# Group-norm statistics three units ahead of the convolution, and x and the result laid out by chunk in DRAM

### What does this kernel compute?

```python
def _gn(v, G=32, eps=1e-5):
    g = v.reshape(B_, H_, W_, G, C_ // G)
    m = jnp.mean(g, axis=(1, 2, 4), keepdims=True)
    s = jnp.var(g, axis=(1, 2, 4), keepdims=True)
    return ((g - m) / jnp.sqrt(s + eps)).reshape(v.shape)

def _L0_conv_ref(x, kernel, alpha, bias):
    conv = lax.conv_general_dilated(x, rhs, window_strides=(1, 1), padding='SAME', ..., feature_group_count=ch)
    gate = conv * alpha[0, 0] + bias[0, 0]
    return gate * x + x

x = x + _L0_conv_ref(_gn(x), L0_conv_kernel, L0_conv_alpha, L0_conv_bias)
```

### What was edited?

VectorE takes all 16 statistics of unit u + 3 inside unit u, three, two, three, three, two and three after the six gates; before, it took nine of them there and the other seven one unit later. The subtraction of the mean and the squares move from behind the fourth gate to behind the second, and the root's correction from behind the sixth to behind the fifth. TensorE averages the means of unit u + 2 around its second pair of unit u (before: around the fifth), and the squares of unit u + 2 around the fifth (before: around the first pair of the following unit). The loop is preceded by all 16 statistics of unit 2 instead of nine. In DRAM, x and the result go from (unit, partition, chunk, elements) to (unit, chunk, partition, elements), so that a transfer's 128 rows follow each other.

```diff
                 sp.dma_start(x[:, slot, jobs].rearrange("p n b j -> p (n b j)"),
-                             x_in[u, :, c, :]).then_inc(x_loaded[slot][c], 16)
+                             x_in[u, c]).then_inc(x_loaded[slot][c], 16)
...
-                sp.dma_start(out[u, :, c, :],
+                sp.dma_start(out[u, c],
                              x[:, slot, jobs].rearrange("p n b j -> p (n b j)")
...
-            statistics(2, range(0, 9))
+            statistics(2, range(UNIT_IMAGES))
 
             for u in range(UNITS):
                 near, far = u + 2, u + 3
                 gate(u, 0)
-                if near < UNITS:
-                    statistics(near, range(9, 12))
+                if far < UNITS:
+                    statistics(far, range(0, 3))
                 gate(u, 1)
-                if near < UNITS:
-                    statistics(near, range(12, 16))
-                gate(u, 2)
-                if far < UNITS:
-                    statistics(far, range(0, 2))
-                gate(u, 3)
                 if near < UNITS:
                     subtract_mean(near)
                     square_offsets(near)
                     sum_squares(near)
+                if far < UNITS:
+                    statistics(far, range(3, 5))
+                gate(u, 2)
+                if far < UNITS:
+                    statistics(far, range(5, 8))
+                gate(u, 3)
+                if far < UNITS:
+                    statistics(far, range(8, 11))
                 gate(u, 4)
-                if far < UNITS:
-                    statistics(far, range(2, 5))
-                gate(u, 5)
-                if far < UNITS:
-                    statistics(far, range(5, 9))
                 if near < UNITS:
                     invert_root(near)
                     newton_product(near)
                     newton_correction(near)
                     correct_rstd(near)
                     find_shift(near)
+                if far < UNITS:
+                    statistics(far, range(11, 13))
+                gate(u, 5)
+                if far < UNITS:
+                    statistics(far, range(13, 16))
...
             for u in range(UNITS):
                 for p in range(PAIRS):
-                    if 2 <= u + 1 < UNITS and p == 0:
-                        average_squares(u + 1, 0)
+                    if u + 2 < UNITS and p == 1:
+                        average_means(u + 2, 0)
                     if u + 2 < UNITS and p == 4:
-                        average_means(u + 2, 0)
+                        average_squares(u + 2, 0)
                     convolve(u * PAIRS + p)
-                    if 2 <= u + 1 < UNITS and p == 0:
-                        average_squares(u + 1, 1)
+                    if u + 2 < UNITS and p == 1:
+                        average_means(u + 2, 1)
                     if u + 2 < UNITS and p == 4:
-                        average_means(u + 2, 1)
+                        average_squares(u + 2, 1)
```

More of the change, by code:

```diff
@@ L500, in _lay_out_x @@
                 result[:, :, half * HALF + k, job] = a.transpose(3, 0, 1, 2)
-    return result.reshape(UNITS, P, CHUNKS, CHUNK_JOBS * JOB)
+    result = result.reshape(UNITS, P, CHUNKS, CHUNK_JOBS * JOB)
+    return np.ascontiguousarray(result.transpose(0, 2, 1, 3))
 def _lay_out_taps(kernel):
@@ L547, in _restore @@
     import numpy as np
+    out = out.transpose(0, 2, 1, 3)
     a = out[:, FIRST:FIRST + MAIN_TOTAL].reshape(GROUPS, UNITS_PER_GROUP, 2, COLS, ROWS, JOBS, UNIT_IMAGES, PATCHES)
@@ L577 @@
            for n, a in arrays.items()]
-    shape = (UNITS, P, CHUNKS, CHUNK_JOBS * JOB)
+    shape = (UNITS, CHUNKS, P, CHUNK_JOBS * JOB)
     out = nc.dram_tensor("out", shape, mybir.dt.float32, kind="ExternalOutput").ap()
```

### What does the profiler show before the change?

How to read it: one execution, slowest core, us unless ns; L and a number is a source line. 1 busy time by engine, 2 the same in 40 slices (tenths; PEclk the granted TensorE clock), 3 DMA queues, 4 the chain that set the end, 5 groups by cost and what they waited for, 6 DMA issues and landing times.

```text
span 1093.0 us, 32329 instructions
## 1 busy us (share of the span) xinstructions
PE 950.8 (87%) x13824; PEld 660.2 (60%) x13824; DVE 940.9 (86%) x1989; ACT 659.1 (60%) x1186; POOL 805.5 (74%) x388
## 2 busy tenths in 40 slices
PE   0889889889889889889889889889889889899897
PEld 0556656566656566556566566656566566666564
DVE  5798898898898898898898898898898898898873
ACT  3565665665765665765665765665755655755661
POOL 0377777777777777777777777777777777777787
PEclk9999999999999999999999999999999999999999
DMA  9599999999999999999999999999999999999744
GB/s 356 215 348 351 339 346 340 344 345 348 344 346 339 348 344 347 342 344 343 348 344 347 344 343 337 350 353 337 350 338 339 348 353 340 344 345 336 278 170 203
DMA packets 60624, 362.73 MB, mean 332 GB/s; under 512 B 7105, under 2 KB 11329, under 8 KB 60481
## 3 DMA queue, kind: packets, MB, share of 16 engines
q1 hardware_dynamic: 60480, 360.67, 90.4%
HBM read 184.49 MB, written 176.16 MB: 330 GB/s over the span
## 4 chain that ended last, share of the span: by engine, by line
DVE 51%; PE 34%; issue 14%; DMA 1%; DVEq 0%; SPq 0%; POOLq 0%; POOL 0%; ACT 0%
DVE moments L228 33%; PE conv L378 31%; DVE t L284 13%; PE averages L345 3%; DVE scratch L261 1%; DVE scratch L266 1%; DVE rstd L271 1%; DVE rstd_raw L257 1%; DMA x<-x_in 1%; DVEq L283 0%; DVE shift L276 0%; POOLq L57 0%; POOL x L462 0%; SPq L123 0%; DVE square_sum L252 0%
## 5 line engine op out<-in xcount | busy, mean ns | idle before, releaser
L462 POOL TENSOR_TENSOR x<-x,t 128x896 f32<-128x896 f32 x384 | 805.3, 2097 | 283.0 <-DVE t L284 282.9
L378 PE MATMUL conv<-g,weights 64*64 64x448 f32 (+1 forms) x12288 | 938.2, 450 | 18.8 <-DVE t L284 18.8
L378 PEld LDWEIGHTS conv<-g,weights 64*64 64x64 f32 x12288 | 631.2, 133 | 277.3 <-issue 114.1
L199 ACT ACTIVATE g<-x,shift,rstd 128x336 f32<-128x336 f32 x1024 | 580.8, 661 | 161.5 <-DVE shift L276 161.5
L284 DVE SCALAR_TENSOR_TENSOR t<-conv,bias_plus_one,g 128x896 f32<-128x896 f32 x384 | 439.5, 1145 | 118.9 <-PE conv L378 118.9
L228 DVE BATCH_NORM_STATS2 moments<-x 128x6 f32<-128x336 f32 x1024 | 447.7, 496 | 4.2 <-DMA x<-x_in 4.2
L192 ACT ACTIVATE std<-averages,eps 128x16 f32<-128x16 f32 x64 | 17.6, 275 | 235.5 <-PE averages L345 235.5
L345 PE MATMUL averages<-moments,matrices 64*64 64x16 f32 x1024 | 49.6, 209 | 113.9 <-DVE moments L228 113.7
L345 PEld LDWEIGHTS averages<-moments,matrices 64*64 64x64 f32 x1024 | 45.3, 136 | 144.6 <-DVE moments L228 121.0
L186 ACT ACTIVATE weights<-taps,tap_scale 128x504 f32<-128x504 f32 x96 | 61.4, 705 | 0.0
L345 PEld LDWEIGHTS averages<-square_sum,matrices 64*64 64x64 f32 x512 | 40.4, 133 | 2.9 <-DVE square_sum L252 2.0
(11 more groups left out here) (10 smaller groups left out, 5.9 us busy)
## 6 DMA issues: line engine op xcount, KB each, us to landing
x<-x_in SPq DMA_DIRECT2D x192, 896.0 KB, 7.9
out<-x SPq DMA_DIRECT2D x192, 896.0 KB, 4.9
taps<-taps_in SPq DMA_DIRECT2D x32, 252.0 KB, 8.0
matrices<-matrices_in SPq DMA_DIRECT2D x1, 64.0 KB, 4.1
masks<-masks_in SPq DMA_DIRECT2D x1, 1.5 KB, 3.9
alpha<-alpha_in SPq DMA_DIRECT2D x1, 0.5 KB, 4.2
bias<-bias_in SPq DMA_DIRECT2D x1, 0.5 KB, 5.1
```

The lines of the kernel that those rows point to most:

```text
L199: last = nc.scalar.activation(g[:, u % G_SLOTS, :, b, 1:1 + PATCHES], x[:, u % X_SLOTS, :, b, :], ACT.Identity, scale=rstd[:, u % 2, b:b + ...
L378: return nc.tensor.matmul(conv[pair % PSUM_PAIRS][into * HALF:(into + 1) * HALF, j, :, first:last], weights[inputs, u // UNITS_PER_GROUP % ...
L462: nc.gpsimd.tensor_tensor(xp, xp, tp, ALU.add).then_inc(pair_added, 1)
```

### How fast was the old version?

| what | value |
|---|---|
| time, median of 3 runs | 1094.95 us (1094.72 to 1095.02) |
| profiled execution: its own time | 1094.77 us |
| profiled execution: span in the trace | 1093.0 us |
| TensorE matmuls busy | 950.8 us (87%) |
| VectorE busy | 940.9 us (86%) |
| GpSimd busy | 805.5 us (74%) |
| ScalarE busy | 659.1 us (60%) |
| x loads, result stores | 192 + 192 transfers of 896 KB |
| transfer queue q1, share of 16 engines | 90.4% |
| chain that ended last | VectorE 51%, TensorE 34%, issue 14%, DMA 1% |
| mean granted TensorE clock | 0.998 |

### Did it help?

Slower: a run takes 22.5% more time than it did.

The changed kernel takes 1341.62 us (median of 4 runs, 1336.34 to 1344.86) against 1094.84 us before: 1.2253 times as long, with a 95% interval of 1.2203 to 1.2303.

What follows compares the result with a forecast made beforehand. No engine was saturated before; after, VectorE's 14.83 us of work plus a 2.85 us wait make 17.68 us a unit, 1.23 more than 16.45, 75 us in 61 units: 1171 us, from 1148 to 1190.

Steps and rivals of the forecast that it cites:

- The stall: TensorE ahead of its second pair, asking for the averages: stands for one gate and three statistics, 2.30 us.
- The step that failed: VectorE, its queue emptied while TensorE stands: waits for the averages and a whole pair, 2.85 us a unit, nothing overlapping.
- The sum: Steady unit: 14.83 us of VectorE's work plus 2.85 is 17.68, 1.23 over 16.45; 75 us in 61 units.
- Start and end: Seven statistics added ahead of the loop, first unit without a wait, last without statistics: nearly cancel.
- The layout: Contiguous DRAM layout: bytes and rows of one partition unchanged, loads not what the loop waits for; given nothing.
- The other side: TensorE reaching its second pair after the statistics are done: idle 1.62 us gone from 61 units, about 996 us; faster 0.05.

### Why was the prediction wrong: the way right, one term far too small?

**The main cause.** The changed kernel lost 246.8 us. In each unit the stall of TensorE for the statistics grew from 1.41 to 3.27 us and left VectorE with nothing to do, and in or shortly behind each of these longer stalls but one TensorE's granted clock fell from 2.4 GHz to 1.2. The stall itself is worth about a third: with useless matmuls in the wait, so that the convolution stood as long as in the changed kernel but TensorE was not idle, the kernel took 1181.64 us at a mean granted clock of 0.998, 87.3 us over the kernel before. The other 160.0 us, up to 1341.62, are the clock, which the wait brought down to a mean of 0.847.

**The stall: right in kind, too short in size.** The prediction held that TensorE now asks for the averages of the means one step after the pair which VectorE must still gate ahead of the last three statistics, and so stands for a gate and three statistics, 2.30 us. The trace shows 3.27 us: when TensorE stops, VectorE has two other statistics ahead of that gate, and the gate begins 0.83 us later. No run has a wait of 2.30 us, so whether the clock would have stayed up behind a wait of the forecast length is not shown. The prediction also held that VectorE, its queue emptied, then waits for the averages and a whole pair; its idle time does stand there and almost nowhere else. With the averages of the means asked for one pair later and all else as changed, the wait was 0.83 us and the kernel took 1027.01 us, 67.3 us less than before the change.

**The step that failed: "VectorE, which has then emptied its queue, must wait for the averages and a whole pair: 510.33 - 507.48 = 2.85 us".** That duration was taken from the kernel before, where TensorE resumed from a wait of 1.41 us with its clock at 1.00. Behind a wait of 3.27 us the same averages and pair ran at 0.50, 1.2 GHz instead of 2.4, and VectorE stood 5.34 us, and 0.33 us more ahead of the next gate. The prediction priced the wait and took the rate of the work behind it as given. At full clock the term was right: with the wait filled with matmuls VectorE's idle time is 2.91 us, and in one early unit of the changed kernel, in which the clock did not fall, it is the same 2.91 us.

**The sum.** The prediction had 17.68 us for a unit, 75 us more in 61 units, and 1171 us in all (1094.95 and 75 make 1170). At full clock the unit takes 17.78 us (wait filled) and 17.77 us (the early unit), and the kernel with the wait filled, 1181.64 us, lies within the stated 1148 to 1190. With the clock falling the unit takes 20.48: 14.81 of VectorE's work, 5.34 and 0.33. That is 4.03 us more than 16.45; over 60 units the trace has 3.97 us more on average, 238.0 us, and with the start and the end the two traced executions differ by 243.7 us.

The Trainium skill (TensorE: Matmul & The Clock Gate, HAM oscillation — how this bites in real kernels) describes such a fall of the clock for a kernel that waits for transfers: where TensorE idles long enough between bursts, it is throttled again and each burst begins slow. The trace agrees for the unit looked at: 0.50 in the 1-us windows behind the 3.27 us stall, 1.00 ahead of it.

**Start and end: nearly right.** The prediction let the additions ahead of the loop, the first unit without a wait and the last without statistics nearly cancel. Ahead of unit 1's first gate the changed kernel lost 6.5 us and behind unit 61's it gained 0.9. The first unit has a wait after all: TensorE asks for the means of unit 2 at its second pair and stands 3.64 us until the 16 statistics ahead of the loop are done.

**The layout: right.** The prediction gave it nothing. Put alone into the kernel before, it took 1094.32 us against 1094.31, ratio 1.0002.

**The other side.** The prediction named, as the way to end not slower, that TensorE might come late enough to find the statistics done, with 996 us. The changed kernel never does, but the run that asks one pair later comes close: 1027.01 us, with 0.83 us of waiting left in a unit.

### What carries over to other kernels?

Before work that another engine needs is moved to an earlier place in that engine's order, look up what the producer must still do at that moment; here the last three statistics sat behind a gate that itself hung on TensorE's previous pair. A stall of TensorE costs the time for which it leaves the next engine without work (2.91 us of VectorE's here at full clock) and, where the granted clock falls, the slower rate of the work behind it as well (5.34 us where it fell): whoever lengthens a wait on TensorE reads the clock as well as the durations, and takes no duration from behind a shorter wait. A mean granted clock well under 1 on one core is the first thing to look at, and windows of 1 us around the wait show where it fell.

### What did the runs show of the hardware that was not expected?

Waits of the same length did not always bring the clock down: in the changed kernel, one unit's wait of 3.26 us, which ended at 79.75, was followed by a clock of 1.00 throughout, while the other waits of 3.25 to 3.28 us were followed by 0.50. What sets this one apart was not tried. Waits of 1.41 us in each unit (the kernel before) and 0.83 us (averages one pair later) left the mean clock at 0.998.

Nor did the clock always fall at the same place. In the unit looked at above it fell during the wait: it was 0.67 in the last whole microsecond of the standstill, and 0.50 in the windows from 608 to 614, although TensorE was at work again from 608.49. All waits from the one that ended at 116.91 on go like this: the first averages behind them take 0.49 to 0.50 us instead of 0.34. Behind two earlier waits, of 3.26 us up to 60.34 and of 3.27 us up to 97.51, the first averages still took 0.34 us, and the clock fell only when TensorE was already at work on the pair (windows of TensorE behind the first of the two, 1 us each):

```profile
60.00:61.00 1.00, 0.66 (x14) 1.00 0.96 394
61.00:62.00 1.00, 1.00 (x12) 0.61 1.09 459
62.00:63.00 1.00, 1.00 (x10) 0.50 0.98 402
```
